# Rows of the first two expert blocks turned by TensorE instead of by DMA, in a fused attention and mixture-of-experts kernel

**Trace summary.** The page is one execution under the profiler, slowest core; times in us unless marked ns, Lnnn a source line. Parts: engine busy times, 40 slices in busy tenths (PEclk is TensorE's granted clock), DMA queues, the critical chain, the costliest instruction groups (busy, mean ns, idle before and its releaser), DMA issues.

```text
span 1084.3 us, 24135 instructions
## 1 busy us (share of the span) xinstructions
PE 1029.4 (95%) x9630; PEld 822.3 (76%) x9630; DVE 679.6 (63%) x1229; ACT 446.9 (41%) x689; POOL 325.6 (30%) x226
## 2 busy tenths in 40 slices
PE   5998999999999999999999999999999964999996
PEld 5765886688678867886797769777977744899995
DVE  6899547654765576557645764576456675666664
ACT  5453335333443343335334442443344471344442
POOL 0000064206321632253225222522230002354553
PEclk9998999999999999999999999999999975999998
DMA  9664727672776277638663774477546599744552
GB/s 351 232 106 91 148 82 146 133 150 79 148 145 136 79 162 132 135 99 153 137 123 110 136 151 107 123 134 139 122 135 117 104 326 302 205 80 75 75 75 31
DMA packets 303244, 149.39 MB, mean 138 GB/s; under 512 B 272320, under 2 KB 292022, under 8 KB 301984
## 3 DMA queue, kind: packets, MB, share of 16 engines
q1 hardware_dynamic: 292960, 123.46, 51.1%
q0 software_dynamic: 10176, 24.39, 9.2%
HBM read 56.96 MB, written 23.61 MB: 74 GB/s over the span
## 4 chain that ended last, share of the span: by engine, by line
PE 75%; DMA 13%; DVE 6%; issue 5%; ACT 0%; POOLq 0%; POOL 0%; SPq 0%; DVEq 0%
PE ps L1088 46%; PE ps L1174 18%; DMA out_dram<-arena 12%; PE ps L1178 9%; DVE arena L759 1%; DVE arena L769 1%; DMA arena<-yn_rows_dram,arena 1%; DVE arena L805 1%; DVE arena L820 1%; DVE arena L803 0%; DMA arena<-in_x_dram 0%; DMA arena<-arena 0%; PE ps L1096 0%; ACT arena L573 0%; PE ps L1253 0%
## 5 line engine op out<-in xcount | busy, mean ns | idle before, releaser
L1088 PE MATMUL ps<-arena 128*128 128x169 f16 (+7 forms) x6570 | 709.7, 269 | 21.4 <-DMA arena<-arena 11.5
L1088 PEld LDWEIGHTS ps<-arena 128*128 128x128 f16 (+1 forms) x6570 | 529.0, 99 | 186.6 <-issue 19.3
L1174 PE MATMUL ps<-arena 128*128 128x256 f16 (+1 forms) x1936 | 225.9, 273 | 0.4 <-DMA arena<-arena 0.4
L591 ACT ACTIVATE arena<-arena,shift 128x1354 f32<-128x1354 f32 x88 | 125.4, 1425 | 236.9 <-DVE arena L782 207.6
L1174 PEld LDWEIGHTS ps<-arena 128*128 128x128 f16 (+1 forms) x1936 | 189.0, 98 | 26.0 <-issue 0.6
L769 DVE CUSTOM_DVE_ANT_0 arena<-ps,arena 128x1354 f32<-128x1354 f32 x88 | 137.7, 1565 | 97.2 <-PE ps L1088 62.8
L573 ACT ACTIVATE arena<-ps 128x676 f16<-128x676 f32 (+5 forms) x139 | 102.7, 744 | 198.9 <-PE ps L1088 197.5
L494 POOL TENSOR_TENSOR arena<-arena,wscale 128x1024 f32<-128x1024 f32 x32 | 60.8, 1901 | 410.6 <-DMA arena<-in_L_ffn_W_dram 333.8
L782 DVE TENSOR_TENSOR arena<-arena 128x1354 f16<-128x1354 f32 x88 | 151.3, 1719 | 48.0 <-DMA arena<-arena 31.8
L820 DVE SCALAR_TENSOR_TENSOR arena<-ps,arena 128x678 f16<-128x678 f32 (+3 forms) x120 | 108.7, 915 | 107.8 <-ACT arena L573 107.7
L573 ACT ACTIVATE arena<-arena 128x1354 f16<-128x1354 f32 (+4 forms) x120 | 138.9, 1163 | 70.9 <-DMA arena<-arena 63.9
(11 more groups left out here) (131 smaller groups left out, 316.8 us busy)
## 6 DMA issues: line engine op xcount, KB each, us to landing
arena<-in_L_ffn_W_dram SPq DMA_DIRECT2D x32, 512.0 KB, 4.4
w_split_dram<-arena POOLq DMA_DIRECT2D x32, 512.0 KB, 5.0
arena<-w_split_dram SPq DMA_DIRECT2D x8, 2048.0 KB, 10.2
arena<-in_adj_dram SPq DMA_DIRECT2D x1, 4062.0 KB, 17.1
arena<-arena SPq DMA_TRANSPOSE x205, 3.7
arena<-in_L_gnn_Wk_dram SPq DMA_DIRECT2D x4, 512.0 KB, 6.9
arena<-in_L_gnn_Wq_dram SPq DMA_DIRECT2D x4, 512.0 KB, 10.0
arena<-in_L_gnn_Wv_dram SPq DMA_DIRECT2D x4, 512.0 KB, 13.1
```

The source lines that it names most:

```text
L591: A.activation(prob[:, 0:N], logits, ACT.Exp, bias=shift[:], scale=1.0 / HALF, accum_out=col(sums, t)).then_inc(s["exp_done"], 1)
L1088: last = M.matmul(dst, lhs(a), rhs(b), start=start and n == 0, stop=stop and n == 2)
L1174: last = M.matmul(out_ps, probT[0:k, i % 2, 0, c * P:(c + 1) * P], vo[0:k, b, c, :], start=c == 0 and b == 0, stop=False)
```

**Old kernel.**

| what | before |
|---|---|
| time, median of 3 | 1086.86 us (1085.87 to 1089.49) |
| the profiled execution, its own time | 1086.13 us |
| its span | 1084.3 us |
| TensorE busy | 1029.4 us, 95% |
| VectorE busy | 679.6 us, 63% |
| ScalarE busy | 446.9 us, 41% |
| GpSimd busy | 325.6 us, 30% |
| mean granted TensorE clock | 0.977 |

**Computes.**

```python
gate_logits = x_flat @ Wg + bg
gate_top_k, gate_idx = jax.lax.top_k(gate_logits, 2)
gate_scores = jax.nn.softmax(gate_top_k, axis=-1)
h = jax.nn.gelu(jnp.einsum('td,edf->etf', x_flat, W1) + b1[:, None, :], approximate=False)
expert_out = jnp.einsum('etf,efd->etd', h, W2) + b2[:, None, :]
...
moe_out = jnp.sum(topk_out * gate_scores[:, :, None], axis=1)
return moe_out.reshape(B, S, D) + x
```

**Change tried.** For blocks 0 and 1, TensorE turns the gathered rows, in four transposes of 128 x 128 into PSUM bank 0 (`block_T`), and VectorE copies the bank into the buffer of turned rows (`x_parts`). The other 27 blocks are turned by DMA as before. In TensorE's stream the transposes of block 0 stand ahead of its product, those of block 1 behind it and ahead of the gate sums. In VectorE's stream the copy of block 0 stands ahead of the four products for the gates (L1066), that of block 1 behind them and ahead of the copy of block 1's low W1 part. SyncE's stream loses both turns, and with them two waits for gathers that stood ahead of weight loads.

```diff
--- before.py
+++ after.py
@@ -234,6 +234,7 @@
         O_BANK = (6, 7)
         ynT_ps = [ps[:, b, 0:D].bitcast(F16) for b in (4, 5, 1, 2)]
         H_BANK, Y_BANK, LAST_Y_BANK = 1, 3, 5
+        xt_bank = ps[:, 0, 0:D].bitcast(F16)
         glog_ps = ps[:, 3, 0:T * E].rearrange("p (t e) -> p t e", e=E)
         rank = ps[:, 7, 0:(T + 1) * E].rearrange("p (t e) -> p t e", e=E)
         token_ps, gate_ps = ps[:, 4, 0:BLOCKS], ps[:, 5, 0:BLOCKS]
@@ -251,7 +252,7 @@
             row_hot_ready block_hot_ready block_id_ready token_done spare_ready token_ready
             gate_hi gate_lo block_gate_ready slot_gate_done slot_gate_ready
             jcmp_ready jexp_ready jmin_ready block_expert_ready route_ints route_consts
-            base_scale_ready base_bias_ready base_ready yn_stored base_stored b2_loaded experts_ready ex_w ex_h gelu_done ex_h_hi ex_h_lo ex_o
+            base_scale_ready base_bias_ready base_ready yn_stored base_stored b2_loaded experts_ready ex_T ex_x ex_w ex_h gelu_done ex_h_hi ex_h_lo ex_o
             y_sum ys_ready mixed""".split()
         s = {n: sem(n) for n in names}
         w_loaded = [sem(f"w_loaded{c}") for c in range(12)]
@@ -432,13 +433,10 @@
             def x_turn(j):
 
                 sp.wait_ge(x_in[j % XR], 16 * (j // XR + 1))
-                if j >= 2:
-                    sp.wait_ge(s["ex_h"], 2 * (j - 1))
+                sp.wait_ge(s["ex_h"], 2 * (j - 1))
                 sp.dma_start_transpose(xT[:, j % 2, :, :, :].rearrange("p s f n -> p (s f) n"), xb[:, j % XR, :]).then_inc(x_turned[j % 2], 16)
 
-            x_turn(0)
             experts_in((3,))
-            x_turn(1)
             expert_in(5)
             experts_in((4,))
             x_turn(2)
@@ -553,7 +551,10 @@
                 gather(j)
             for j in range(BLOCKS):
                 if j + XR < BLOCKS:
-                    pool.wait_ge(x_turned[j % 2], 16 * (j // 2 + 1))
+                    if j < 2:
+                        pool.wait_ge(s["ex_T"], j + 1)
+                    else:
+                        pool.wait_ge(x_turned[j % 2], 16 * (j // 2))
                     pool.wait_ge(x_in[j % XR], 16 * (j // XR + 1))
                     gather(j + XR)
                 pool.wait_ge(s["ys_ready"], j + 1)
@@ -1010,6 +1011,11 @@
             dve.wait_ge(s["gate_lo"], 1)
 
 
+            def x_parts(j):
+
+                dve.wait_ge(s["ex_T"], j + 1)
+                V.tensor_copy(xT[:, j, :, :, :].rearrange("p s f n -> p (s f n)"), xt_bank).then_inc(s["ex_x"], 1)
+
             def w1_low(j, place, e):
 
                 dve.wait_ge(s["experts_ready"], e + 1)
@@ -1061,11 +1067,13 @@
             e = experts_of(V, 0, 2)
             dve.wait_ge(s["ynsp_lo"], T)
             w1_low(0, 0, e[0])
+            x_parts(0)
             for a in range(2):
                 for k in range(2):
                     V.tensor_tensor(block_gate[:, a, k, :, :], block_hot[:, k, :, :],
                                     gate_s[:, a, k, :].unsqueeze(2).to_broadcast([P, T, BLOCKS]), ALU.mult).then_inc(s["block_gate_ready"], 1)
 
+            x_parts(1)
             w1_low(1, 1, e[1])
             dve.wait_ge(s["slot_gate_done"], 1)
             V.tensor_scalar(slot_gate, gate_ps, 1.0 / S_G, None, ALU.mult).then_inc(s["slot_gate_ready"], 1)
@@ -1253,6 +1261,15 @@
                     last = M.matmul(token_ps, row_hot[:, k, t, :], block_id[:, k, t, :], start=k == 0 and t == 0, stop=k == 1 and t == T - 1)
             last.then_inc(s["token_done"], 1)
 
+            def block_T(j):
+
+                pe.wait_ge(x_in[j], 16)
+                if j > 0:
+                    pe.wait_ge(s["ex_x"], j)
+                for q in range(2 * DT):
+                    last = M.transpose(xt_bank[:, q * P:(q + 1) * P], xb[:, j, q * P:(q + 1) * P], ident16[:])
+                last.then_inc(s["ex_T"], 1)
+
             def w1_part(e, place, a, k, ft):
 
                 if a == 1:
@@ -1261,7 +1278,10 @@
 
             def block_H(j, e, place, first=False):
                 pe.wait_ge(s["experts_ready"], e + 1)
-                pe.wait_ge(x_turned[j % 2], 16 * (j // 2 + 1))
+                if j < 2:
+                    pe.wait_ge(s["ex_x"], j + 1)
+                else:
+                    pe.wait_ge(x_turned[j % 2], 16 * (j // 2))
                 pe.wait_ge(s["ex_w"], j + 1)
                 for half in range(2):
                     if not first:
@@ -1299,7 +1319,9 @@
 
             pe.wait_ge(s["block_expert_ready"], 1)
             e = experts_of(M, 0)
+            block_T(0)
             block_H(0, e[0], 0, first=True)
+            block_T(1)
             pe.wait_ge(s["block_gate_ready"], 4)
             for k in range(2):
                 for t in range(T):
```

**Outcome.** The kernel needs nearly the same time, 0.35% less.

| what | before | after |
|---|---|---|
| time, median | 1087.55 us (20 runs) | 1084.11 us (20 runs) |
| ratio | | 0.9965, 95% interval 0.9952 to 0.9979 |
| profiled execution, its own time | 1086.13 us | 1084.11 us |
| its span | 1084.3 us | 1082.2 us |
| mean granted TensorE clock | 0.977 | 0.980 |

The kernel became faster by 0.35%, and the interval excludes no change. In the two traces the stage ahead of the expert blocks ended at different moments: the VectorE step that finishes the list of rows for the gathers starts at 901.20 us before and at 902.45 us after, though the change touches nothing ahead of it.

What follows compares the result with a forecast made beforehand. TensorE was taken to idle ahead of block 0 and bind from there on. Block 0 starting 3.6 us earlier, less block 1's 0.45 and some 0.2 us, gave 1086.9 - 2.9 = 1084.0 us, range 1081.8 to 1086.8.

Steps and rivals of the forecast that it cites:

- What binds: At the first blocks TensorE waits 4.9 us for block 0's turned rows; from there it binds, so gains should reach the end.
- the chain of scatters: Later in the expert blocks: scatters run at nearly TensorE's pace and may swallow some tenths of the gain.
- The price of the other way: Ahead of block 0: transposes 0.45 us, copy 0.6 us, about 1.3 us with releases; block 0 starts 3.6 us earlier.
- What is given back: Between blocks 0 and 1: transposes 0.45 us, VectorE copies some 0.2 us; block 1 starts 2.9 to 3.0 us earlier.
- The loads: SyncE's earlier expert loads may shorten the first scatter, 9.41 us, and spare a few tenths of later waits.
- hold up the gathers: Expert 5's load runs against the gathers; block 0 or 1 gets rows some 4 us later: 1088 us; slower 0.08.
- The sum: Whole kernel: -2.9 us, from 1086.9 to 1084.0 us; chances 0.39 faster by over 0.3%, 0.53 within, 0.08 slower.

**Why the prediction was right, and where a step fell short.**

The main cause: block 0's gathered rows reach TensorE in turned form sooner. In the changed kernel block 0's first product starts 1.28 us after its gather lands, before it was 4.90 us after the issue of the DMA turn; counted from the step that ends the list of rows, it starts at 7.34 us instead of 11.21, 3.87 us earlier. With VectorE's copy of block 0 repeated until block 0 started at 11.65 us, and everything else of the change kept, the kernel took 1.0003 of the time before (0.9981 to 1.0024): the gain was gone. The changed kernel itself took 0.9965 (0.9952 to 0.9979). No single one of these ratios would carry this, since one and the same kernel differed by 0.37% between two sets of runs. Together they point one way: the three kernels in which both blocks were turned by TensorE and block 0 started early took 0.9957 to 0.9965, and the three kernels other than the one before in which block 0 started late (its copy repeated, only block 1 turned by TensorE, and the kernel before with two loads moved) took 1.0003, 0.9986 and 1.0023. With the same two loads moved in both, the changed kernel was 0.44% faster than the kernel before by the medians. So the gain needs block 0's early start. That start alone did not always bring it: with block 0 turned by TensorE and block 1 by DMA the ratios were 0.9978, 1.0015 and 0.9982.

- **What binds.** The prediction said that TensorE waits for block 0's turned rows and binds from there on, so that what the start gains reaches the end. That held in the traces of before and after: 3.87 us at block 0's start, 3.72 us at the last result. TensorE is busy 20.00 of 20 us in a late stretch of both. It also feared that the chain of scatters would swallow some tenths; before, the chain that ended last ran through the scatters, after, it ran through TensorE until close to the end, and only 0.15 us of the 3.87 were missing there.
- **The price of the other way.** Estimated were 0.45 us for four transposes at the half clock and 0.6 us for the copy, 1.3 us in all with releases. Measured were 0.61 and 0.42 us and 1.28 us in all. The transposes cost 0.16 us more because the 0.45 us were read from the chain of waits, which counts of each piece only what lies on the chain: in the timeline before, the same four transposes are busy 0.59 us at the half clock. The bound that the copy was read from, 0.69 us for 2048 columns inside SBUF, was right as a bound: out of PSUM 512 columns took 0.42 us. By the Trainium skill, VectorE: DVE Perf Modes, section "The three transpose paths", a 128x128 transpose of bf16 takes 390 ns on TensorE and 1309 ns by DMA. The order of the two agrees with this trace (four of them, in f16, in 0.61 us and a copy of 0.42 us, against a DMA turn of 4.7 us to landing); four in a row took TensorE 0.61 us and not four times 390 ns.
- **What is given back.** The prediction took 0.65 us off for block 1, whose transposes and copies lie between two products. The gain fell from 3.87 us to 3.13 at block 1's start, so 0.74 us. What this suggests, that the kernel would do better with block 0 alone, does not hold: with only block 0 turned by TensorE block 1 did start earlier, at 13.62 us, and yet the time was 0.9978 in one set of runs and 1.0015 in another. In its trace TensorE stood 1.30 and 3.30 us ahead of blocks 3 and 4, and the DMA turn of block 4 took 12.5 us to land beside the last two weight loads. The account of block 1 by the rows around it left that stretch out.
- **The loads.** The prediction expected the earlier load of expert 5 to shorten the first scatter by some tenths and feared that it would hold up the gathers. The scatter took 8.9 us instead of 9.41, and the gather of block 0 took 5.54 us beside 5.83 before. With that load held back until the gathers of blocks 0 and 1 had landed, the changed kernel still took 0.9957 of the time before, so by the time the gain does not hang on the early load. The traces leave it a part. With the load issued 2.4 us after the list (the changed kernel, and the one with block 0's copy repeated) TensorE waited at most 0.5 us ahead of blocks 3 and 4, and the first scatter took 8.9 and 9.1 us. With it at 6.9 to 8.6 us and the loads of experts 6 and 7 in their old places (load held, block 0 alone twice, block 1 alone) TensorE waited 2.1 to 3.3 us ahead of block 4, and the scatter took 10.9 to 11.9 us. Among the kernels with those places only the one before had a late load and a wait of no more than 0.76 us. The prediction put the early load at a few tenths; if these single executions are typical, it spares more once block 0 starts early. The fast median with the load held speaks against that, and the runs do not settle it.
- **The sum.** It was -2.9 us, 1084.0 us, which is 0.27%, and the larger chance, 0.53, was given to a change within 0.3%, against 0.39 for faster by over 0.3%. Measured were 1084.11 us against 1087.55, so 3.4 us by the medians and 3.8 us by the ratio (0.35% of 1087.55). The mechanism held; the sum was short by 0.5 to 0.9 us, of which the traces place 0.2 us in block 0's and block 1's start and 0.6 us in TensorE's shorter waits later. That the forecast time lies within 0.2 us of the measured one is in part luck: the time before was 0.7 us higher in 20 runs than in the first 3, which made up for the gain that the sum lacked.

What stays open is how much block 1's part is worth. Three kernels with both blocks turned by TensorE and block 0 early (as changed, with the load held, with the loads of experts 6 and 7 spaced out) took 0.9965, 0.9957 and 0.9963; three sets with block 0 alone took 0.9978, 1.0015 and 0.9982. Every set of the first kind is below every set of the second, but the same kernel differed by 0.37% between two sets, and a wait ahead of block 4 appeared as well in the changed kernel with the load held (2.60 us), which was the fastest by ratio. Block 0 alone also had the load of expert 5 late, at 8.4 to 8.6 us after the list, so its shortfall may belong to block 1's part or to that load; no run separates the two. Waits at the turns near the weight loads are seen in the traces; that they are what block 0 alone lost to is argued, not shown. Moving two of those loads took the waits away ahead of block 4 and brought one of 1.40 to 1.67 us ahead of block 8, and the kernel before with them moved measured 0.23% slower (0.08% to 0.38%), less than two sets of one kernel differed by.

**What to carry to other kernels.**

Where an engine stands idle at the start of a long stage that it then binds, look for the last transfer ahead of its first work: a wait of 4.9 us on a DMA turn, replaced by 1.3 us of work on TensorE and VectorE, which had stood idle there, came out at the end nearly whole. An earlier start moves later work towards transfers that share the DMA engines, so read the next waits too, and do not take the removal of a part that costs 0.7 us in one place for a gain. For effects of 0.3%, let several kernels that share the supposed cause, and one that takes only the cause away, point the same way, since a single set of 12 runs can be off by as much.

**What the runs showed of the hardware.**

- A DMA turn of 128x512 had a median of 3.3 us to landing over the 29 blocks of the kernel before and took 4.7 us for block 0. For block 4 it took 8.9 us before, 8.1 in the changed kernel and 12.5 with block 0 alone turned by TensorE, with two 2 MB loads issued some 4 and 8 us ahead. By the Trainium skill, DMA: Bandwidth & Descriptors, section "Issuing engines are not separate DMA queues", all transfers end up on the same 16 DMA engines and interleave there whichever engine issued them; the trace with block 0 alone agrees, in that the scatter issued by GpSimd within 1.5 us of that turn took 11.4 us, against a median of 4.3 us for the scatters before.
- TensorE's clock was at half (granted 0.50, 1.2 GHz) during the idle time ahead of block 0 in all traces, and rose to full (2.4 GHz) during or right after block 0's product. In the two traces of one and the same kernel, the one with block 0 alone turned by TensorE, block 0's 48 matmuls took 5.30 and 3.98 us, though they followed the same four transposes and 0.68 us of idle time in both. In the first the granted clock was still 0.50 from 4 to 5 us into the product, in the second it was 0.92 from 2 to 4 us into it. A single trace thus carries 1.3 us that no change made.
- The end of the row list, ahead of all that these kernels differ in, lay between 898.3 and 902.5 us in ten traces. A comparison of two spans as a whole can put up to this 4.1 us on the change.
